# GpSimd's 128x1024 operations in two fused transformer layers as four operations on 128x256

### What is the reference?

```python
h = layernorm(x) * (1 + ca) + sa
x = x + ga * attention(h)       # layer 0 causal, 4 groups of 4 heads; layer 1 with a memory term (elu), 8 groups
h = layernorm(x) * (1 + cb) + sb
x = x + gb * experts(h)         # layer 0: 64 experts, 6 a token; layer 1: 32 experts, 4 a token, capacity 160
```

### Which lines change?

In both layers every GpSimd operation on 128x1024 becomes four operations on 128x256, one per tile of rows (for `low`, half rows of each of the two channel halves); only the last of the four signals the semaphore. The operations are the residual sums, the gates, the two steps of `hb`, and the minimum for elu: five lines of layer 0 (L554, L560, L566, L573, L576) and eight of layer 1 (L1636, L1638, L1649, L1657, L1670, L1674, L1683, L1689), each run once a batch. Samples of the diff, the others being of the same form:

```diff
 # layer 0, t == 10
-                        rows = xb[:, b % 2].rearrange("p i (g n) -> p i g n", g=G)
-                        TT(rows, rows, att[:, :, :, :].rearrange("p g i n -> p i g n"), ALU.add).then_inc(c_x1, 1)
+                        for i in range(QB):
+                            rows = xb[:, b % 2, i].rearrange("p (g n) -> p g n", g=G)
+                            last = TT(rows, rows, att[:, :, i, :], ALU.add)
+                        last.then_inc(c_x1, 1)
 # layer 1, t == 15
-                        g.tensor_scalar(low[:, :, :], full[:, 0:2, :], 0.0, None, ALU.min).then_inc(a_low, 1)
+                        for m in range(CC):
+                            for i in range(2):
+                                last = g.tensor_scalar(low[:, m, i * 256:(i + 1) * 256], full[:, m, i * 256:(i + 1) * 256], 0.0, None, ALU.min)
+                        last.then_inc(a_low, 1)
 # layer 1, t == 21
-                        TT(hb[:, b % 2, :, 0:C], hb[:, b % 2, :, 0:C], gates[:, 1, :].unsqueeze(1).to_broadcast([P, QB, C]), ALU.add).then_inc(c_hrow, 1)
+                        for i in range(QB):
+                            last = TT(hb[:, b % 2, i, 0:C], hb[:, b % 2, i, 0:C], gates[:, 1, :], ALU.add)
+                        last.then_inc(c_hrow, 1)
```

More of the change, by code:

```diff
@@ L553, in side_work @@
                     pool.wait_ge(g_gated, QB * z + QB)
-                    TT(xb[:, z % 2], xb[:, z % 2], gated[:, :, :], ALU.add).then_inc(base_ok, 1)
+                    for i in range(QB):
+                        last = TT(xb[:, z % 2, i], xb[:, z % 2, i], gated[:, i], ALU.add)
+                    last.then_inc(base_ok, 1)
                 if live(b):
@@ L558, in side_work @@
                         pool.wait_ge(gates_ld, 16 * (b + 1))
-                        rows = att[:, :, :, :].rearrange("p g i n -> p i g n")
-                        TT(rows, rows, gates[:, 0, :].rearrange("p (g n) -> p g n", g=G).unsqueeze(1).to_broadcast([P, QB, G, 4 * D]),
-                           ALU.mult).then_inc(c_att, 1)
+                        for i in range(QB):
+                            last = TT(att[:, :, i, :], att[:, :, i, :], gates[:, 0, :].rearrange("p (g n) -> p g n", g=G), ALU.mult)
+                        last.then_inc(c_att, 1)
                     if t == 10:
@@ L572, in side_work @@
                             pool.wait_ge(sent[b % 2], 16 * QB * K * (b // 2))
-                        TT(hb[:, b % 2], xn_c[:, :, :], gates[:, 2, :].unsqueeze(1).to_broadcast([P, QB, C]), ALU.mult).then_inc(c_hrow, 1)
+                        for i in range(QB):
+                            last = TT(hb[:, b % 2, i], xn_c[:, i], gates[:, 2, :], ALU.mult)
+                        last.then_inc(c_hrow, 1)
                     if t == 22:
                         pool.wait_ge(c_hrow, 2 * b + 1)
-                        TT(hb[:, b % 2], hb[:, b % 2], gates[:, 1, :].unsqueeze(1).to_broadcast([P, QB, C]), ALU.add).then_inc(c_hrow, 1)
+                        for i in range(QB):
+                            last = TT(hb[:, b % 2, i], hb[:, b % 2, i], gates[:, 1, :], ALU.add)
+                        last.then_inc(c_hrow, 1)
                 if t == 27 and 1 <= p < B:
@@ L1635, in side_work @@
                         pool.wait_ge(base_ld, 32 * (a + 1))
-                        do(TT(acc[:, a % 2], acc[:, a % 2], gate0[:, :].unsqueeze(1).to_broadcast([P, QB, C]), ALU.mult))
+                        for i in range(QB):
+                            last = TT(acc[:, a % 2, i], acc[:, a % 2, i], gate0[:, :], ALU.mult)
+                        do(last)
                     if t == 1:
-                        TT(x[:, a % 3], acc[:, a % 2], base_in[:, :, :], ALU.add).then_inc(x_ok, 1)
+                        for i in range(QB):
+                            last = TT(x[:, a % 3, i], acc[:, a % 2, i], base_in[:, i], ALU.add)
+                        last.then_inc(x_ok, 1)
                     if t == 6:
@@ L1669, in side_work @@
                         pool.wait_ge(c_sum, b + 1)
-                        do(TT(t4[:, :, :], t4[:, :, :], gates[:, 0, :].unsqueeze(1).to_broadcast([P, QB, C]), ALU.mult))
+                        for i in range(QB):
+                            last = TT(t4[:, i], t4[:, i], gates[:, 0, :], ALU.mult)
+                        do(last)
                     if t == 10:
@@ L1673, in side_work @@
                             pool.wait_ge(base_st[b % 2], 16 * (b // 2))
-                        TT(xb[:, b % 2], x[:, b % 3], t4[:, :, :], ALU.add).then_inc(c_x1, 1)
+                        for i in range(QB):
+                            last = TT(xb[:, b % 2, i], x[:, b % 3, i], t4[:, i], ALU.add)
+                        last.then_inc(c_x1, 1)
                     if t == 13:
@@ L1682, in side_work @@
                             pool.wait_ge(sent[b % 2], 16 * QB * K * (b // 2))
-                        TT(hb[:, b % 2, :, 0:C], xn[:, 1], gates[:, 2, :].unsqueeze(1).to_broadcast([P, QB, C]), ALU.mult).then_inc(c_hrow, 1)
+                        for i in range(QB):
+                            last = TT(hb[:, b % 2, i, 0:C], xn[:, 1, i], gates[:, 2, :], ALU.mult)
+                        last.then_inc(c_hrow, 1)
                         g.iota(hb[:, b % 2, :, ID_COL].bitcast(I32), pattern=[[P, QB]], base=b * S, channel_multiplier=1).then_inc(pown, 1)
```

### What did one profiled run look like?

One profiled execution on the slowest core, in us unless ns is written; L12 is line 12 of the kernel. 1 busy time (PEld: TensorE's weight loads), 2 busy tenths in 40 slices (PEclk: granted clock), 3 DMA queues, 4 the chain that ended last, 5 costly groups with the idle time before them and its releaser, 6 DMA issues. The chain is left out here.

```text
span 2864.1 us, 41538 instructions
## 1 busy us (share of the span) xinstructions
PE 2010.3 (70%) x12156; PEld 980.4 (34%) x12157; DVE 1841.8 (64%) x4102; ACT 1289.8 (45%) x2828; POOL 1153.9 (40%) x1176
## 2 busy tenths in 40 slices
PE   3177787778772369996247788888888888873680
PEld 1044444444331258885102222222222222221350
DVE  3155777777773535554256889898978787853464
ACT  0045454435340135663116665666666666650130
POOL 1112345544452510002544353837474734325580
PEclk7588998899886689998558999998989899985795
DMA  3633443444427256775364331323232212100687
GB/s 101 216 92 117 130 153 127 131 133 146 137 73 227 88 162 216 219 217 169 92 213 130 85 86 57 117 59 92 63 86 69 79 42 57 42 22 9 148 181 254
DMA packets 352204, 346.42 MB, mean 121 GB/s; under 512 B 92972, under 2 KB 321443, under 8 KB 352026
## 3 DMA queue, kind: packets, MB, share of 16 engines
q1 hardware_dynamic: 271786, 215.19, 25.2%
q0 software_dynamic: 42880, 107.56, 12.4%
q10 hardware_dynamic: 37360, 21.52, 2.7%
HBM read 176.64 MB, written 182.50 MB: 125 GB/s over the span
## 5 line engine op out<-in xcount | busy, mean ns | idle before, releaser
L1853 DVE TENSOR_REDUCE negmax_l<-side_l 128x1 f32<-128x512 f32 x1024 | 672.9, 681 | 188.6 <-PE side_l L2100 186.4
L1811 ACT ACTIVATE pt_l<-st_l 128x512 f32<-128x512 f32 x1024 | 551.9, 595 | 317.8 <-PE st_l L2112 312.4
L2100 PE MATMUL side_l<-ks_l,qs_l 48*128 48x512 bf16 x1024 | 360.1, 418 | 86.0 <-DVE negmax_l L1853 70.7
L2112 PE MATMUL st_l<-qs_l,ks_l 51*128 51x512 bf16 x1024 | 342.8, 413 | 73.7 <-DMA qs_l<-mparts_l 64.9
L763 DVE TENSOR_REDUCE negmax_l<-side_l 128x1 f32<-128x384 f32 (+3 forms) x512 | 241.1, 483 | 211.3 <-PE side_l L1069 207.7
L718 ACT ACTIVATE wall<-st_l 128x256 f32<-128x256 f32 (+3 forms) x512 | 200.6, 434 | 247.5 <-PE st_l L1082 229.5
L2120 PE MATMUL pv_l<-pt_l,vb_l 128*32 128x512 f32 x2048 | 298.6, 657 | 12.1 <-ACT oT_l L1721 10.5
L1068 PE MATMUL side_l<-wall 96*128 96x384 bf16 (+3 forms) x512 | 167.6, 330 | 126.5 <-DVE negmax_l L763 68.2
L535 POOL DMA_INDIRECT xs_d<-hb_l,gidx x192 | 194.7, 1014 | 151.8 <-DVE gidx L918 95.5
L1602 POOL DMA_INDIRECT yk_l<-ys_d,gidx x192 | 188.9, 984 | 45.1 <-issue 40.2
L2100 PEld LDWEIGHTS side_l<-ks_l,qs_l 48*128 48x128 bf16 x1024 | 75.6, 96 | 374.6 <-DVE negmax_l L1853 247.3
(11 more groups left out here) (357 smaller groups left out, 4056.8 us busy)
## 6 DMA issues: line engine op xcount, KB each, us to landing
xin_e<-xs_d SPq DMA_DIRECT2D x64, 512.0 KB, 4.3
ys_d<-y_e SPq DMA_DIRECT2D x64, 512.0 KB, 3.2
xs_d<-zrow_l POOLq DMA_DIRECT2D x7, 3072.0 KB
wall<-q_stack SPq DMA_DIRECT2D x32, 384.0 KB
qs_l<-q_stack SPq DMA_DIRECT2D x128, 96.0 KB
xs_d<-zrow_l POOLq DMA_DIRECT2D x1, 11264.0 KB
acc_d<-hb_l POOLq DMA_DIRECT2D x2, 4608.0 KB, 34.4
wall<-in_L_ffn_w_experts ACTq DMA_DIRECT2D x8, 1024.0 KB, 5.6
```

Source lines behind the costliest of these rows:

```text
L1811: act(pt[:, s % 2, ORDER[o], :], st[:, (g * 4 + o) % 3, :], ACT.Exp, scale=scale).then_inc(exp_done, 1)
L1853: V.tensor_reduce(negmax[:, u % 2, max_col(j), s:s + 1], side[:, n % 3, :], axis=AX.X, op=ALU.max, negate=True).then_inc(items, 1)
L2100: mm(side[:, n % 3, :], qs[k][r:r + RD, h, s * P:(s + 1) * P], ks[k][r:r + RD, :], start=True, stop=True).then_inc(mx_done, 1)
L2112: mm(st[:, n % 3, :], ks[k][r:r + KR, s * P:(s + 1) * P], qs[k][r:r + KR, h, :], start=True, stop=True).then_inc(st_done, 1)
```

### How fast was the old version?

| what | value |
|---|---|
| time, median of 3 runs | 2869.27 us (2860.69 to 2869.44) |
| the profiled execution | 2865.97 us, span 2864.1 us |
| busy: TensorE, VectorE, ScalarE, GpSimd | 70%, 64%, 45%, 40% of the span |
| layer 0, 300 to 700 us: TensorE, VectorE, GpSimd busy | 318.99, 306.02, 195.51 of 400 us |
| layer 1, 1700 to 1900 us: TensorE, VectorE, GpSimd busy | 166.62, 169.40, 91.33 of 200 us |
| GpSimd on 128x1024: L560, L1638, L1649 | 2343, 2357, 2816 ns each, 8 times a line |
| VectorE, mean of one: L907 128x256, L1975 128x128, L2025 128x1024 | 1583, 1282, 1724 ns, 8 times a line |
| VectorE, mean of one: L1875 128x256 | 657 ns, 32 times |
| VectorE idle before L1853 (negmax of layer 1), until TensorE's scores | 186.4 us |
| TensorE idle before L2100 (those scores), until VectorE's negmax | 70.7 us |

### What did the forecast say?

VectorE and TensorE were taken to hold each other in both attention loops: of 70 us of VectorE waiting, 50 goes, some 40 net, two thirds on the path, 27 us less, with GpSimd's growth in slack: 2842 us, likely 2815 to 2868.

### Faster or slower?

About level: a run takes 0.49% less time than it did.

The kernel after takes 2854.66 us (median of 10 runs, 2846.41 to 2866.07) against 2869.92 us for the kernel before in the same session (10 runs, 2860.69 to 2873.2): ratio 0.9951, 95% interval 0.9934 to 0.9967. That is 14 us less by the ratio (15 by the medians); forecast were 27.

A forecast was written before the change was run, and what follows sets the result against it.

The forecast's parts named there:

- The mechanism: Attention loops, both layers: VectorE waits out whole GpSimd operations; quarters cut the longest hold from 2.36 to about 0.6 us.
- The size of the relief: VectorE's waiting behind GpSimd: three quarters goes, 50 us, some 40 after the share that narrower GpSimd operations cause.
- The six lines that the forecast counted: VectorE's weighted add (31 us too much), shift comparison (13), and L907, L1875, L1975, L2025 (some 26 together).
- the 70 of the prediction: VectorE over the kernel: about 70 us of its busy time is waiting, mostly for 2.36 us GpSimd operations.
- The step that failed: GpSimd's list: its length is not the limit; it grows by at most 104 x 0.6 us, in a stream with slack.
- The share that reaches the end: VectorE's relief of some 40 us: about two thirds lies on the path coupled with TensorE, 27 us.
- The other side: Rival: VectorE does not get in between GpSimd's quarters; holds grow to 2.98 us, waits some 18 us, 2887 us; slower 0.09.

The follow-up runs named there:

- halves: Against the kernel before, all thirteen 128x1024 GpSimd lines as two operations of 128x512 each, in place of four of 128x256; ratio 1.0019 (1.0007 to 1.0032).

### Why the kernel became faster, and by half of what was forecast

**The cause of the gain.** VectorE operations, most of them with two inputs in SBUF, stood behind whole GpSimd operations of 2.36 us. A quarter takes about 0.69 us (2.77 for four), and VectorE's busy time fell by 55.7 us, nearly all of it in lines that had waited: one comparison in layer 0's routing went from 2.54 to 0.92 us. Waits of over 0.8 us became fewer, from 66 (116 us) to 20 (25 us). The gain that can be measured comes from layer 0: with the cut there alone the kernel took 0.9967 of before and layer 0's loop was 13.9 us shorter, with the cut in layer 1 alone it took 0.9998 (the two together come to 10 us, the full change to 14, which their intervals allow).

**The mechanism was right.** The prediction said that VectorE waits for a GpSimd operation to end, and that it gets in between quarters. With GpSimd operations of nearly the same length that only write, in six of layer 1's eight lines, VectorE's busy time in that loop fell by 22.7 us and the kernel by 14 us; so it is the reading that holds VectorE, not GpSimd being busy. The Trainium skill, "SBUF — State Buffer", "Who interferes with whom", says that a VectorE instruction with two SBUF inputs contends with a GpSimd instruction that reads SBUF and not with one that only writes; the 22.7 us agree. The Trainium skill, "SBUF — State Buffer", "SBUF: two separate sides", says that whoever starts first holds the other off for the whole instruction. The trace agrees on the length, in both directions: the 128x1024 elu operation on VectorE took 3.90 us for 1.2 before, and in the kernel after GpSimd's four quarters took 3.83 us for 2.77 behind it. It does not show the order: by the records elu had started 0.46 us ahead of GpSimd's operation both times, and it was held off by the whole operation and went ahead of the quarters. What decides this is open.

**The size of the relief was a little low.** Forecast were 40 us of VectorE time, measured 55.7. The six lines that the forecast counted held 75 us of waiting by their shortest instances (the 70 of the prediction has 26 us for four of them, which come to 32), and 30 in the kernel after: 45 less. The other 10 us lie in lines that were not counted, such as a 16x128 cast of layer 0 (17.6 to 7.8 us in all).

**The step that failed.** GpSimd's own length was taken not to be the limit, and to grow in a stream with slack. The growth itself was forecast well (at most 62 us, measured 66.9), but it was priced at nothing, as GpSimd's busy share of under half was read as slack. Memsets of about 0.37 us ahead of each of layer 1's eight lines, which read nothing and whose result nothing uses, made the kernel 13 us slower (1.0045), and memsets of 0.70 us 17 to 21 us (1.0073). Four quarters cost 0.41 us more than one whole operation, undisturbed. So in layer 1 the shorter waits are worth up to about 14 us (by the six lines that only wrote), a list longer by a similar amount costs about 13, and with both the cut in layer 1 alone came out at 0.9998. That the two cancel is worked out from separate programs and is not exact: the short memsets added 24.6 us of GpSimd time, the quarters in layer 1 33.3, and the operations that only wrote took 8.9 off. The 27 us of the forecast had the gain of both layers in it and no price for the list; what the longer list costs in layer 0 was not measured.

**Where the price is paid is open.** In the run with layer 1 cut alone, TensorE waited 14.5 us less for VectorE's maxima in layer 1's loop and 12.5 us more for the rows of maxima that GpSimd splits before they are sent. With the longer memsets and nothing cut the same two waits moved the same way, by 8.7 and 10.3 us, and with the operations that only wrote, so with no longer list, the second grew by 4.1 only; so far the longer list looks like the reason. But with the shorter memsets neither wait moved, although the kernel became 13 us slower, and with the longer ones most of the loss was seen ahead of and behind the loop.

**The share that reaches the end.** Two thirds of VectorE's relief were taken to lie on the path. In layer 0's loop it was 9.2 of 23.1 us (13.9 of 24.6 with layer 0 cut alone); in layer 1's loop, without a longer GpSimd list, 12.8 of 22.7. Half is the better figure. A likely reason, not tested, is that VectorE is idle for part of each loop, waiting for scores (186.4 us in layer 1 before, 195.1 after), and a wait that ends before the next scores come costs nothing.

**The other side.** The prediction's main rival was that VectorE would not get in between quarters, which made 2887 us. The time rules it out as a whole, but it did happen in places: of another comparison of layer 0, which took 0.43 us in the kernel before, the longest instance took 1.89 us in the kernel after, behind the quarters of one addition. With halves it happened more often (70 waits of over 0.8 us, 107 us in all): one elu operation took 2.76 us longer than undisturbed behind two halves that ran without a gap, VectorE's busy time fell by 1.9 us in all, two halves took 2.50 us where the whole took 2.36, and the kernel became 5 us slower (1.0019). A quarter (0.69 us) is as long as the negmax reduction (0.68) that VectorE runs between its two-input operations, so quarters can pass beside the reductions where halves meet the next operation; that fits layer 0's rows, where three routing operations took 4.94 us with whole operations, 3.72 with halves and 2.16 with quarters, but it was not tested by itself. Why halves relieve nothing in layer 1 stays open.

### What carries over to other kernels?

Where operations of one engine wait for those of another, as VectorE's for GpSimd's here, look in the trace for operations whose mean lies far above their minimum: that difference is the wait. Cutting the operation of the engine that holds the other can bring part of it back. Price what the cut adds to the cut engine's list as well, by a dummy operation of that length put in front: GpSimd's busy share of 40% looked like slack here, and 0.37 us ahead of each of 64 operations cost 13 us. Do it stage by stage: here the cut pays in one layer and comes out even in the other.

### What did the runs show of the hardware that was not expected?

- Cutting a GpSimd addition is not free and not even: 2.36 us as one on 128x1024, 2.50 us as two, 2.77 us as four, by the spans of the hb lines in the timelines.
- A waiting VectorE operation does not always get in at the first boundary: with halves, an elu whose record starts 0.38 us ahead of GpSimd's first half took 3.97 us for 1.2 and ended 1.09 us after the second half. With quarters, an elu that started 0.46 us ahead of the first went before all four.
- Operations with a single tensor input in SBUF wait as well: the 128x256 scaling on VectorE, by one factor a row, took 336 ns at least and 2705 at most in the kernel before; the longest overlaps a whole GpSimd operation of 2.39 us.
